# Head of an attention-free MoE block: another order of the work of the first batches on all engines

### Which function is being tuned?

```python
# X: (B=8, S=256, D=128), all float32; 8 experts, top 2, F=512
K = exp(X @ Wk);  V = X @ Wv
S_ = cumsum(K * V, axis=1) / (cumsum(K, axis=1) + 1e-6)
x = layernorm(X + (S_ * sigmoid(X @ Wq)) @ Wc)
rw = softmax(x.mean(axis=1) @ Wr + br)          # one router decision per batch
w, idx = top_k(rw, 2);  w = softmax(w)
y = x + sum_k w_k * (gelu(x @ W1[idx_k] + b1[idx_k]) @ W2[idx_k] + b2[idx_k])
out = layernorm(y) * gamma + beta
out = layernorm(out)
```

### Which lines change?

Nothing is added or taken away but one warm-up matmul (four in place of three). The input x of batch 0 is loaded by a transfer of its own, ahead of the second piece of the transposed input, and the identity, router weights and rows ahead of the later pieces. TensorE makes the key projections of all pieces ahead of most value and query ones, and the first expert's first half ahead of batch 1's transposes. ScalarE takes the exponentials of the keys first and the tanh of the queries later. VectorE takes batch 0's residual sum, statistics and router ahead of the scans and reciprocals of batches 1 and 2, and batch 2's residual sum behind batch 1's router. In the loop only batch 0's first down projection moves.

```diff
--- before.py
+++ after.py
@@ -30,7 +30,7 @@
     GB = 512 // S
     G, GS = B // GB, GB * S
     P = G + GB - 1
-    WARM = 3
+    WARM = 4
     R = 4
     assert D == 128 and S == 256 and B % 2 == 0 and B >= 6
 
@@ -209,15 +209,15 @@
         def _(sp):
             for b in range(GB):
                 sp.dma_start(xt[:, b * S:(b + 1) * S], xt_d[:, b * S:(b + 1) * S]).then_inc(in_xt[b], 16)
-            for g in range(1, G):
+            sp.dma_start(x_tok[:, 0:NT, :], x_d[0:1].rearrange("b (j t) d -> t (b j) d", t=128)).then_inc(in_x[0], 16)
+            sp.dma_start(xt[:, GS:2 * GS], xt_d[:, GS:2 * GS]).then_inc(in_xt[pieces(GB) - 1], 16)
+            sp.dma_start(ident[:, :], ident_d).then_inc(in_small, 16)
+            sp.dma_start(wr[:, :], wr_d).then_inc(in_small, 16)
+            sp.dma_start(rows[:, :], rows_d.partition_broadcast(128)).then_inc(in_small, 16)
+            for g in range(2, G):
                 sp.dma_start(xt[:, g * GS:(g + 1) * GS], xt_d[:, g * GS:(g + 1) * GS]
                              ).then_inc(in_xt[pieces(GB * g) - 1], 16)
-                if g == 1:
-                    sp.dma_start(x_tok[:, 0:GB * NT, :], x_d[0:GB].rearrange("b (j t) d -> t (b j) d", t=128)).then_inc(in_x[0], 16)
-                    sp.dma_start(wr[:, :], wr_d).then_inc(in_small, 16)
-                    sp.dma_start(rows[:, :], rows_d.partition_broadcast(128)).then_inc(in_small, 16)
-                    sp.dma_start(ident[:, :], ident_d).then_inc(in_small, 16)
-            sp.dma_start(x_tok[:, GB * NT:, :], x_d[GB:].rearrange("b (j t) d -> t (b j) d", t=128)).then_inc(in_x[1], 16)
+            sp.dma_start(x_tok[:, NT:, :], x_d[1:].rearrange("b (j t) d -> t (b j) d", t=128)).then_inc(in_x[1], 16)
 
             def fetch(b):
 
@@ -373,30 +373,32 @@
             project_k(1)
             attn_out(0)
             project_v(1)
+            project_k(2)
+            project_k(3)
+            transpose_x1(0)
             project_q(1)
-            project_k(2)
+            router(0)
             project_v(2)
-            transpose_x1(0)
-            project_k(3)
-            router(0)
             attn_out(1)
             project_q(2)
             project_v(3)
+            project_q(3)
+            up(0, 0, range(0, NF // 2))
+            transpose_x1(1)
+            up(0, 0, range(NF // 2, NF))
+            router(1)
             attn_out(2)
-            project_q(3)
-            transpose_x1(1)
-            up(0, 0, range(0, NF // 2))
-            router(1)
-            up(0, 0, range(NF // 2, NF))
             for b in range(B):
                 if 0 < b and b + 2 < B:
                     transpose_x1(b + 2)
                 up(b, 1)
                 if b == 0:
+                    down(b, 0)
                     transpose_x1(b + 2)
                 if b + 3 < B:
                     attn_out(b + 3)
-                down(b, 0)
+                if b > 0:
+                    down(b, 0)
                 if b + 2 < B:
                     router(b + 2)
                 if b + 1 < B:
@@ -485,22 +487,24 @@
                     act.wait_ge(out_dma[b % 2], 16 * (b // 2))
                 norm(2, u[b % 2], fin[b % 2], b, fin_ok)
 
-            for p in range(P - 2):
+            for p in range(GB):
                 exp_k(p)
                 copy_v(p)
                 tanh_q(p)
-            exp_k(P - 2)
+            exp_k(GB)
+            copy_v(GB)
+            exp_k(GB + 1)
             norm1(0)
-            copy_v(P - 2)
+            exp_k(GB + 2)
             evacuate_x1t(0)
-            exp_k(P - 1)
-
             act.wait_ge(const_ok, 3)
             nc.scalar.activation(gelu_warm[:, :], ones[:, 0:1], ACT.Gelu)
-            tanh_q(P - 2)
-            copy_v(P - 1)
+            tanh_q(GB)
+            copy_v(GB + 1)
+            tanh_q(GB + 1)
             norm1(1)
-            tanh_q(P - 1)
+            copy_v(GB + 2)
+            tanh_q(GB + 2)
             evacuate_x1t(1)
             router_tanh8(0)
             gelu(0, 0)
@@ -573,7 +577,7 @@
             def add_x(b):
 
                 dve.wait_ge(attn_in_ps, b + 1)
-                dve.wait_ge(in_x[0 if b < GB else 1], 16)
+                dve.wait_ge(in_x[min(b, 1)], 16)
                 nc.vector.tensor_tensor(res1[b % R][:, :, :], attn_ps.rearrange("p (j d) -> p j d", d=D),
                                         x_tok[:, b * NT:(b + 1) * NT, :], ALU.add).then_inc(res1_ok, 1)
 
@@ -734,42 +738,42 @@
             gate_kv(0)
             attend(0)
             sum_keys(1)
-            sum_kv(1)
-            sum_keys(2)
             add_x(0)
             pair_stats(0, res1[0], 0, res1_ok, 1)
-            gate_kv(1)
             prepare_norm(0, 0)
             invert_keys(1)
+            sum_kv(1)
+            gate_kv(1)
             attend(1)
-            invert_keys(2)
             dve.wait_ge(in_small, 48)
             add_br(0)
-            sum_kv(2)
             sort_logits(0)
+            find_experts(0)
+            sum_keys(2)
             add_x(1)
-            find_experts(0)
             pair_stats(0, res1[1], 1, res1_ok, 2)
-            gate_kv(2)
             below_top(0)
             prepare_norm(0, 1)
+            invert_keys(2)
+            sum_kv(2)
+            gate_kv(2)
             attend(2)
-            sum_kv(3)
+            exp_denominator(0)
+            exp_inverse(0)
             sum_keys(3)
+            add_br(1)
+            sort_logits(1)
+            find_experts(1)
+            below_top(1)
             add_x(2)
             pair_stats(0, res1[2], 2, res1_ok, 3)
+            exp_value(0)
+            prepare_norm(0, 2)
+            invert_keys(3)
+            sum_kv(3)
             gate_kv(3)
-            prepare_norm(0, 2)
             sum_keys(4)
-            exp_denominator(0)
-            add_br(1)
-            exp_inverse(0)
-            sort_logits(1)
-            exp_value(0)
-            find_experts(1)
-            below_top(1)
             exp_sum(0)
-            invert_keys(3)
             attend(3)
             for b in range(B + 1):
                 last, now, soon, attn, far = b - 1, b, b + 2, b + 3, b + 4
```

### What does the profiler show before the change?

The page is one execution under the profiler, slowest core; times in us unless marked ns, Lnnn a source line. Parts: engine busy times, 40 slices in busy tenths (PEclk is TensorE's granted clock), DMA queues, the critical chain, the costliest instruction groups (busy, mean ns, idle before and its releaser), DMA issues.

```text
span 95.0 us, 1905 instructions
## 1 busy us (share of the span) xinstructions
PE 81.3 (86%) x484; PEld 68.7 (72%) x484; DVE 73.3 (77%) x261; ACT 58.8 (62%) x160; POOL 54.2 (57%) x102
## 2 busy tenths in 40 slices
PE   5989996956979999999995999599999999999200
PEld 4558642533849999999994998599999999999100
DVE  1069799998879999997998899798573571687980
ACT  3224568848791946279518950995698658669140
POOL 0003426054603924888588768968867967999500
PEclk9999999999999999999999999999999999999975
DMA  1898800027858349527802880387497387001011
GB/s 49 240 275 240 261 14 0 0 33 187 280 136 242 129 111 244 150 38 234 272 19 62 248 237 7 103 247 212 115 244 174 90 255 223 13 7 52 3 55 56
DMA packets 12618, 13.20 MB, mean 139 GB/s; under 512 B 1216, under 2 KB 8128, under 8 KB 12608
## 3 DMA queue, kind: packets, MB, share of 16 engines
q1 hardware_dynamic: 12320, 12.82, 48.2%
q10 hardware_dynamic: 288, 0.26, 1.0%
HBM read 12.03 MB, written 1.05 MB: 138 GB/s over the span
## 4 chain that ended last, share of the span: by engine, by line
PE 31%; DVE 28%; POOL 15%; issue 9%; ACT 8%; DMA 5%; ACTq 0%; DVEq 0%; POOLq 0%
PE bank L328 13%; PE bank L344 11%; POOL rstd L866 7%; DVE k_inv L552 6%; DMA wkvqc<-in_wkvqc 5%; PE bank L265 4%; DVE stats L583 3%; ACT z L441 3%; ACT x L441 3%; POOL zg L899 2%; DVE y L651 2%; DVE o_t L570 2%; DVE u L710 2%; POOL x_b L887 2%; POOL shift L869 2%
## 5 line engine op out<-in xcount | busy, mean ns | idle before, releaser
L328 PE MATMUL bank<-x_t,w1b 128*128 128x256 f32 x128 | 30.8, 384 | 0.0
L866 POOL TENSOR_TENSOR rstd<-var_eps,neg_half 128x2 f32<-128x2 f32 x22 | 17.6, 801 | 20.4 <-DVE var_eps L588 20.4
L344 PE MATMUL bank<-w,h_t 128*128 128x128 f32 x240 | 29.2, 275 | 0.0
L344 PEld LDWEIGHTS bank<-w,h_t 128*128 128x128 f32 x240 | 28.8, 192 | 0.5
L462 ACT ACTIVATE h_t<-bank,w1b 128x256 f32<-128x256 f32 x64 | 25.5, 476 | 4.3 <-PE bank L328 4.3
L328 PEld LDWEIGHTS bank<-x_t,w1b 128*128 128x128 f32 x128 | 23.0, 190 | 2.6
L441 ACT ACTIVATE x<-res,shift,rstd 128x128 f32<-128x128 f32 x16 | 7.0, 486 | 12.8 <-POOL shift L869 12.7
L552 DVE RECIPROCAL k_inv<-k_sum 128x256 f32<-128x256 f32 x8 | 13.9, 1742 | 0.0
L860 POOL TENSOR_TENSOR kv<-k_exp,v_sb 128x256 f32<-128x256 f32 x8 | 6.1, 764 | 8.7 <-ACT v_sb L429 8.7
L273 PE MATMUL bank<-xt,wkvqc 128*128 128x512 f32 x18 | 8.6, 593 | 0.0
L651 DVE SCALAR_TENSOR_TENSOR y<-bank,w_top,x_b 128x256 f32<-128x256 f32 x8 | 3.8, 481 | 5.4 <-POOL x_b L887 5.4
(11 more groups left out here) (62 smaller groups left out, 121.1 us busy)
## 6 DMA issues: line engine op xcount, KB each, us to landing
w1b<-in_w1b SPq DMA_DIRECT2D x16, 258.0 KB, 3.1
w<-in_w SPq DMA_DIRECT2D x16, 256.0 KB, 3.8
b<-in_b SPq DMA_DIRECT2D x16, 64.0 KB, 3.6
out<-fin SPq DMA_DIRECT2D x8, 128.0 KB, 1.9
xt<-in_xt SPq DMA_DIRECT2D x3, 256.0 KB, 4.9
x_tok<-in_x SPq DMA_DIRECT2D x1, 768.0 KB, 7.0
xt<-in_xt SPq DMA_DIRECT2D x2, 128.0 KB, 3.9
x_tok<-in_x SPq DMA_DIRECT2D x1, 256.0 KB, 4.8
```

What stands on the lines that cost most here:

```text
L328: mm = pe.matmul(h_ps[k][c // 2][:, (c % 2) * S:(c % 2 + 1) * S], w1b[s][:, c * D:(c + 1) * D], x1_t[b % R][:, :], start=True, stop=True)
L344: mm = pe.matmul(out_ps[b % 2][:, k * S + t * D:k * S + (t + 1) * D], h_t[k][:, c, t * 128:(t + 1) * 128], w2[s][:, c, :], start=(c == 0), ...
L866: nc.gpsimd.tensor_tensor(rstd[n][b % R][:, :], var_eps[n][b % R][:, :], neg_half[:, :], ALU.pow).then_inc(rstd_ok[n], 1)
```

### How long did it take before?

| | |
|---|---|
| median of 3 executions | 96.44 us (96.11 to 96.8) |
| profiled execution, its own time | 96.75 us |
| its span in the profile | 95.0 us |
| TensorE busy | 81.3 us (86%) |
| VectorE busy | 73.3 us (77%) |
| ScalarE busy | 58.8 us (62%) |
| GpSimd busy | 54.2 us (57%) |
| VectorE busy from 10 to 16, 16 to 22, 22 to 28, 28 to 34 us | 5.31, 5.97, 5.21, 5.49 of 6 us each |
| TensorE busy in the same stretches | 5.19, 4.83, 4.65, 6.00 of 6 us each |

### What was predicted before the run?

VectorE was taken to bound the head, through o_t of batch 3. That comes 2.4 us later, less 0.6 us for gaps: 96.4 + 1.8 = 98.2 us, range 95.6 to 99.4.

### Faster or slower?

The kernel now needs 1.6% more time.

| | before | after |
|---|---|---|
| median | 96.31 us | 97.93 us (97.67 to 98.22) |
| ratio, 95% interval | | 1.0161 (1.0107 to 1.0215) |
| profiled execution: time, span | 96.75, 95.0 us | 97.67, 95.8 us |
| TensorE busy | 81.3 us | 79.6 us (83% of the span) |
| VectorE busy | 73.3 us | 73.9 us (77%) |

The account below looks back on a forecast made before the run.

Parts of the forecast that it names:

- The bound: Head: VectorE has least room; its o_t of batch 3 (27.39 us) releases everything after, y of batch 0 at 34.62 us.
- Batch 0 forward: Head, VectorE: batch 0's residual sum and expert search move ahead, indices and first expert weights some 2 us earlier.
- Batch 1's logits no earlier: Head: ScalarE's last value and query copies precede batch 1's transposed tile, so its logits stay at 24.2 us.
- 2.6 us more between these logits and o_t of batch 3: VectorE, head: added sums, statistics, gate and scans delay o_t of batch 3 by 2.6 us, ending near 30.2 us.
- 0.6 us given back ahead of y of batch 0: Between o_t of batch 3 and y of batch 0: gaps absorb 0.6 of 2.4 us, y near 36.4 us.
- The rival: TensorE, fed from 21 us, keeps its lead and hides VectorE's later work: 95.0 us; faster by over 1%: chance 0.22.

### Why was the prediction right, and which of its steps failed?

The forecast was 98.2 us, and 97.93 us was measured: the direction, the size and the place were right, two steps were not, and the main cause was not among the terms of the sum. That the sum came within 0.3 us is in part luck.

**The bound: right.** The prediction said that o_t of batch 3, the product of that batch's attention on VectorE, releases all that follows, and that the chain from batch to batch behind y of batch 0 (the first sum of a batch's experts) gives nothing back. The trace that it was read from has a span of 95.0 us, where 21 of 27 further executions of that kernel had 94.2 to 94.6 us; the comparison here is with a second trace of it, of 94.2 us (the typical trace below). In that one o_t of batch 3 starts at 26.67 us and y of batch 0 at 33.81; after the change at 28.21 and 35.34 us. These 1.5 us are found again at the end of the span, which grew by 1.6 us (94.2 and 95.8 us). With batch 1's transposes ahead of the first expert's first half and its evacuation ahead of the last copies VectorE waited 0.35 us less in all, and o_t, y and the span came 0.4 us earlier in the trace; the time of 97.51 us is too near 97.93 to show it by itself. The bound is a near one: with o_t of batch 3 brought forward by 1.73 us other engines held the rest.

**Batch 0 forward: right, and not enough.** It was said that batch 0's experts would be found 2 us earlier; they were found at 15.98 in place of 18.19 us. The first expert's matmuls, foreseen at 21 us, began at 19.81. Much of TensorE's lead was then spent waiting: it stood 1.66 us for o_t of batch 3, where it stood 0.57 us before. It was not all waste: with batch 0's first down projection put back behind that wait the kernel took 99.25 us, 1.3 us more, in its trace with TensorE at a granted clock of 0.50 (2.65 us for a projection that takes 1.78 us at full clock).

**Batch 1's logits no earlier: wrong.** The prediction put them at 24.2 us, as before, because ScalarE has the value and query copies ahead. They came at 22.69 us, 0.8 us earlier than in the typical trace of before (23.46 us) and 1.5 us earlier than in the trace it was read from. The copies fell into the time in which ScalarE would have waited for the transposes anyway.

**2.6 us more between these logits and o_t of batch 3: nearly right.** It was 2.3 us: 5.52 us (22.69 to 28.21) in place of 3.21 us (23.46 to 26.67). The sum itself slipped here: with 2.6 us more o_t ends at 30.4 us and not at 30.2, and 2.4 us is what it went on with.

**0.6 us given back ahead of y of batch 0: wrong.** From the start of o_t of batch 3 to that of y of batch 0 both kernels take 7.1 us. The two errors had opposite signs, 0.8 us too much and 0.6 us too little, and with 0.1 us between 2.4 and 2.3 they left 1.5 us for the 1.8 that were forecast. Had only the first been made, the sum would have come out 0.9 us above the trace, had only the second, 0.5 us below it: that they cancelled was luck.

**The rival, TensorE carrying a lead to the end at 95.0 us, did not come true**: TensorE did begin the first expert early, and then waited 1.66 us for o_t of batch 3.

**The main cause.** VectorE's new order packs the same work less densely. From batch 1's first scan to o_t of batch 3 VectorE runs the same 41 instructions before and after, and takes 18.36 us in place of 16.98 us. That is 1.38 us of the 1.54 us by which this o_t starts later; the other 0.16 us are a later start of the first scan (9.85 in place of 9.69 us). The listed waits on other engines grew by only 0.17 us. The prediction's sum counted which instructions moved behind batch 1's logits instead; moving alone costs nothing in this queue, for what stands behind them no longer stands ahead. The new order puts scan, gate and product of one batch one behind the other, where the old one mixed batches. Two lines of the changed kernel show what that costs:

```profile
19.57 0.63 DVE L560 TENSOR_TENSOR_SCAN kv_sum<-ones,kv 128x256 f32<-128x256 f32 x1
...
20.30 0.43 DVE L567 SCALAR_TENSOR_TENSOR kv_gate<-q_tanh,kv_sum 128x256 f32<-128x256 f32 x1
20.76 0.42 DVE L574 TENSOR_TENSOR o_t<-kv_gate,k_inv 128x256 f32<-128x256 f32 x1
```

and, where GpSimd works beside it:

```profile
12.96 1.79 POOL L864 TENSOR_TENSOR kv<-k_exp,v_sb 128x256 f32<-128x256 f32 x2
...
14.33 0.70 DVE L567 SCALAR_TENSOR_TENSOR kv_gate<-q_tanh,kv_sum 128x256 f32<-128x256 f32 x1
```

In the kernel before (typical trace) neighbours belong to different batches:

```profile
19.53 0.68 DVE L556 TENSOR_TENSOR_SCAN kv_sum<-ones,kv 128x256 f32<-128x256 f32 x1
20.13 0.66 DVE L547 TENSOR_TENSOR_SCAN k_sum<-ones,k_exp 128x256 f32<-128x256 f32 x1
```

The next scan starts 0.60 us after this one, ahead of its end. A gate that needs its scan starts 0.73 us after it, 0.10 us behind its end; next to a product of GpSimd a gate takes 0.70 in place of 0.43 us. Over three batches scans and gates took 1.55 us more, the two routers' small operations 0.49 us more; the reciprocals, products and small differences gave 0.8 us back. GpSimd is not the main part of it. As an estimate from the same places, meeting it costs about 0.9 us after the change (two scans at 0.87 in place of 0.73 us, two gates at 0.74 in place of 0.46 and 0.62 in place of 0.32 us), and cost about 0.6 us before (o_t of batch 1, 0.92 in place of 0.33 us). That leaves 0.9 of the 1.2 us mostly to instructions that wait for the one right ahead of them. With the same instructions only moved apart the 41 took 16.34 us again, y of batch 0 came 0.96 us earlier, and the kernel took 97.20 us in place of 97.9. That gives back about half of the loss; no run parts the instructions that wait for their neighbour from those that meet GpSimd.

**What stays open.** The kernel with the same instructions moved apart is still 0.9 us above the one before, and its trace, of the fastest of ten executions, shows 0.57 us of them: 0.17 us in the stretch of the 41 instructions and 0.40 us in an o_t of batch 3 that ran beside GpSimd (0.83 us). Traces with the fourth warm-up matmul start at two levels, the first exponential at 5.1 to 5.3 or at 5.85 us, and of the changed kernel's two the late one ended later by nearly as much (0.6 us); in four traces with three warm-up matmuls it was never later than 5.27 us. Yet with three of them in the changed kernel the time was 97.87 us, so that the fourth costs anything has not been shown. Leaving out batch 3's reciprocal on VectorE brought o_t of batch 3 forward by 1.73 us and the time not at all (97.96 us): TensorE at half clock and then GpSimd took over. VectorE's queue is the limit that the change lengthened, not the only one near.

### What carries over to other kernels?

When two orders of one in-order queue are compared, add up the places from start to start over the same set of instructions: a list can lose more than a microsecond with nothing added and hardly a wait to be seen, where neighbours that need each other no longer overlap. Bringing one batch forward pays only where that batch's result is what the next engine waits for last, and an order is shared by all engines, so that half of a reordering can be far worse than the whole (here 103.4 us with VectorE's list alone changed, 99.6 with all but VectorE's, 97.9 with both). And one trace is one execution: if its time lies above the median by half of the effect in question, take another before adding up terms.

### What did the runs show of the hardware?

Gates and products on VectorE that met a GpSimd instruction were not slowed in proportion; in these traces they ended 0.27 to 0.29 us after GpSimd did. The gate at 14.33 us ended at 15.03 us, 0.28 us after GpSimd's product (12.96 + 1.79 = 14.75 us); the one of batch 3 began at 26.94 us and ended at 27.64, 0.28 us after this one:

```profile
26.25 1.11 POOL L897 TENSOR_TENSOR x_beta<-x,rows 128x256 f32<-128x256 f32 x1
```

In the kernel before it was o_t of batch 1 that met GpSimd, and took 0.99 us (14.55 to 15.54) where GpSimd ended at 15.27. A scan beside the same kind of product was only lengthened, to 0.77 us at 13.46 us in the changed kernel, where others took 0.63 to 0.68. The Trainium skill, page "SBUF — State Buffer", section "Who interferes with whom", states that a VectorE instruction with two inputs in SBUF contends with a GpSimd instruction that reads SBUF. By that rule gates, products and scans are hit, and the trace agrees (0.70 and 0.99 us in place of 0.43 for a gate and a product, 0.77 in place of 0.63 for a scan).

The Trainium skill, page "VectorE: DVE Perf Modes", section "The DRAIN you can't avoid", reports that semaphores after each of eight copies cost nothing over one after the last. Here neighbours that need each other start 0.73 us apart and neighbours that do not 0.60 us, for a scan of the same shape; the measurement decides for this kernel.

TensorE's granted clock was 0.50 (1.2 GHz) behind a wait of 3.37 us; after waits of 1.7 us ahead of batch 3's residual product it fell in some executions of the same kernel and not in others (0.52 and 1.00 between 30 and 32 us). Both of these executions took 25.8 us from o_t of batch 0 to y of batch 0, so the low clock cost nothing there.
